# GpSimd normalizes one dense item per iteration of the second stage, in a new written order, with flags kept from the first stage and small weights loaded first

## The chip, the cores and the metric

The kernel runs on one core of a Trainium2 chip. The metric is the device time of one execution in microseconds: median 1626.04 us over three runs, 1622.79 to 1627.17. The profiled execution took 1622.74 us, and its trace spans 1620.8 us.

## The reference

There are 50,000 rows of 128 values, 12,500 edges sorted by their destination, each with two types (one of 5, one of 16), and two graph layers. Every row of the output is a dense function of its own row plus what edges add to the rows that they point to:

```python
h = jnp.maximum(_layernorm(x), 0.0)
x = x + gnn0(h)                 # 5 relations: (h @ Ws[r] + bs[r])[src], mean over the edges of a destination
h = jnp.maximum(_layernorm(x), 0.0)
x = x + gnn1(h)                 # two layers of the following kind

W = jnp.einsum('rb,bio->rio', comp, weight)        # 16 relations from 8 bases
m = jnp.einsum('ni,rio->nro', x, W)[src, et]
m = m / max(count of (et, dst), 1)
x = leaky(layernorm(segment_sum(m, dst) + x @ root + bias) * g + b)   # slope 0.1
```

Only the first 128 of the first layer's output columns are used: relations 0 to 3, 32 columns each.

## The kernel before, in words

The rows are done as 100 dense items of 500 rows (125 partitions by 4), the edges as 25 groups of 500. Five programs, one per engine, are written out by hand; each engine's queue is in order, and semaphores join them. What an engine does within an iteration comes from one string of steps per stage (`ORDER_P`, `ORDER_A`, `ORDER_B`, `ORDER_C`): every engine walks the whole string and issues the instructions of a step that are its own. A letter names a piece of work, a digit its place in that piece, and an apostrophe the second dense item of an iteration.

- X, Y and Z are the thirds of a dense item. X0 takes row statistics (VectorE), X1 the root (ScalarE), X2 the scale and shift (VectorE), X3 the normalize into `nd` (ScalarE, L742), X4 transposes `nd` (TensorE, L914), X5 applies the ReLU on the way back (ScalarE, L749), X6 multiplies (TensorE, L924 and L930). Y and Z do the two dense layers: squares and root on ScalarE (L733, L726), scaling on VectorE (L1176), transposes, the affine step (ScalarE, L754), the leaky step (VectorE, L1181) and the next multiplication; Z6 adds the input (VectorE, L1208).
- C counts edges (first stage). E and G are the edges' first layer, I a gather on GpSimd, L a look-up or coefficient step, U, V, M and N the edge rows and messages of the two later layers, O the scatter into the output.

The stages are P (25 iterations, one dense item each: C and XYZ), A (25 iterations, two dense items and one edge group of the first layer), B (25 iterations, one dense item each and the messages of the second layer) and C (25 iterations, messages of the third layer and the scatter, no dense items). Before P stands a head, in which the weights arrive and are centred: VectorE waits for all loads (`ld_w`), sums 18 blocks of weights (L1219), subtracts the mean (L1221) and prepares the bias rows (L1222 to L1233); TensorE's multiplications wait for that (`w_ready`).

GpSimd's part: in P it writes, per group, the place of each destination into `node_row` (L589); in A it gathers the source rows (four DMAs, L545) and the destination rows (four more) and looks up the sources' places (L606); in B and C it gathers message rows from a table (L663), and in C it also scatters the finished rows (L695). Its program is a loop whose body serves any iteration, so each list of indices is first copied into a fixed buffer: `nowidx` (L551) for gathers, `nowout` (L690) for scatters, `nowrow` (L581) and `nowsrc` (L598) for the other two. A count in a register, waited for by the DMAs, joins a copy and what reads it.

The edges' first layer needs two things per edge: a flag that it has the same destination as the edge before (`cont`, L1280, compared on VectorE from destinations broadcast to all partitions), and a mask of its relation (L1279, from broadcast types). SP loads those inputs two groups ahead, in A. In P the counting step C0 makes the same kind of flags, in scratch, and drops them.

Of the kernel before, what the change touches and what calls it, by code (L numbers as in the profile page):

```python
# [22 lines left out]
ALU = mybir.AluOpType  # L23
# [10 lines left out]
B1 = 8  # L34
# [14 lines left out]
NX = 4  # L49
WIDE = 112  # L50
# [4 lines left out]
def gnn_kernel(nc, x, src, dst_ext, dst_both, et_both, et5, w0, b0, v1, comp1, root1, bias1, g1, be1,  # L55
               v2, comp2, root2, bias2, g2, be2, out):
    ctx = ExitStack()
    with ctx:
# [6 lines left out]
        def dram(name, shape, dt=F32):  # L65
# [8 lines left out]
        coef_dram = dram("coef_dram", [NG * R1 * GE])  # L74
# [13 lines left out]
        blockno = sb("blockno", [128, 1])  # L88
# [4 lines left out]
        wsum = sb("wsum", [128, 18])  # L93
# [20 lines left out]
        found = sb("found", [P, NT])  # L114
        nowrow = sb("nowrow", [P, 2, 2 * TG], I32)
        nowsrc = sb("nowsrc", [P, 2, TG], I32)
        rowsrc = sb("rowsrc", [P, 2, TG], I32)
# [6 lines left out]
        contc, hotc, runc, prodc = (scaled[:, m, :] for m in range(4))  # L124
# [26 lines left out]
        nowidx = sb("nowidx", [P, 2, 2 * TG], I32)  # L151
        nowout = sb("nowout", [P, 2, TG], I32)
# [4 lines left out]
        mask = sb("mask", [128, GE])  # L157
# [27 lines left out]
        ld_idx, ld_w = sem("ld_idx"), sem("ld_w")  # L185
# [3 lines left out]
        w_ready = sem("w_ready")  # L189
# [4 lines left out]
        coef_now, coef_turned, coef_ready = sem("coef_now"), sem("coef_turned"), sem("coef_ready")  # L194
        st_coef = [sem("st_coef0"), sem("st_coef1")]
        ld_coef = [sem("ld_coef0"), sem("ld_coef1")]
        tab_cleared, row_now, row_stored = sem("tab_cleared"), sem("row_now"), sem("row_stored")
        src_now, found_now = sem("src_now"), sem("found_now")
        looked = [sem("looked0"), sem("looked1")]
        slots_ready, dests_ready = sem("slots_ready"), sem("dests_ready")  # L200

        d_x = [sem(f"d_x{r}") for r in range(NX)]
        stats, d_var, d_sd, d_rs, d_norm = (sem("stats"), sem("d_var"), sem("d_sd"), sem("d_rs"), sem("d_norm"))
# [7 lines left out]
        now_ready = sem("now_ready")  # L211
# [9 lines left out]
        cont_ready, msg_ready, agg_ready, agg_T, carried, t_mean = (  # L221
            sem("cont_ready"), sem("msg_ready"), sem("agg_ready"), sem("agg_T"), sem("carried"), sem("t_mean"))
# [11 lines left out]
        out_now = sem("out_now")  # L234
# [55 lines left out]
        def coefs_of(i, r0, n):  # L290
            return coef_dram[bass.ds(i * (R1 * GE) + r0 * GE, n * GE)]
# [58 lines left out]
        def steps_in(text):  # L350
# [4 lines left out]
        ORDER_A = steps_in("G0 E0 Z0 X0 Y0 L0 X1 E1 Z1 Z2 Y1 X2 Y2 Z3 G1 Y3 Z4 X3 E2 Y4 E3 Z5 X4 G2 "  # L355
                           "I0 X5 Z6 Y5 X6 I1 G3 E4 Z0' Z1' L5 Z2' Y0' E5 X0' L6 G4 Z3' E6 X1' Y1' G5 X2' "
                           "Z4' X3' Y2' G6 Y3' Z5' X4' L7 E7 G7 Y4' E8 X5' Y5' Z6' X6'")
# [10 lines left out]
        def _(sp):  # L368
# [19 lines left out]
            for l, (root, v) in enumerate(((root1, v1), (root2, v2))):  # L388
                sp.dma_start(wt[:, l, 0, :], root).then_inc(ld_w, 16)
                sp.dma_start(wt[:, l, 1:9, :], v.rearrange("b i o -> i b o")).then_inc(ld_w, 16)  # L390
            for l, (b, g, be, comp) in enumerate(((bias1, g1, be1, comp1), (bias2, g2, be2, comp2))):
                sp.dma_start(brow[:, l, :], b.partition_broadcast(128)).then_inc(ld_w, 16)
                sp.dma_start(bcol[:, l:l + 1], b.unsqueeze(1)).then_inc(ld_w, 16)
                sp.dma_start(ln[:, 2 * l:2 * l + 1], g.unsqueeze(1)).then_inc(ld_w, 16)
                sp.dma_start(ln[:, 2 * l + 1:2 * l + 2], be.unsqueeze(1)).then_inc(ld_w, 16)
                sp.wait_ge(dve_const, 1)
                sp.dma_start(take[96:96 + R1, 2 + BLK + l * B1:2 + BLK + (l + 1) * B1], comp).then_inc(ld_w, 16)
# [94 lines left out]
            def load_x1(i, q):  # L492
                sp.dma_start(x1b[:, q, :, :], rows_of(x1_dram, 0, i)).then_inc(ld_x1[q], 16)
# [979 lines left out]
```

## Time and profile before

| stretch (us) | what | PE busy | DVE busy | ACT busy | POOL busy | granted clock |
|---|---|---|---|---|---|---|
| 0 to 43 | head | 6.16 | 20.13 | 7.75 | 30.41 | 1.00 |
| 43 to 290 | P | 180.92 | 199.05 | 167.03 | 133.48 | 0.85 |
| 306 to 860 | A | 401.23 | 436.16 | 474.16 | 362.58 | 0.80 |
| 882 to 1226 | B | 323.82 | 312.22 | 225.50 | 161.36 | 0.97 |
| 1226 to 1616 | C | 294.58 | 236.74 | 71.92 | 279.82 | 0.83 |

The profiled execution took 1622.74 us, 1.9 us more than its span of 1620.8 us. PE is TensorE, DVE VectorE, ACT ScalarE, POOL GpSimd. Busy time is that of an engine within the stretch; an engine can be half idle and still set the pace, when its idle time lies between things that only it does. In the rows below, a row of a stretch gives the bounds and the length, then the busy time and the instructions of PE, PE's weight loads, DVE, ACT and POOL, the granted clock, the DMA share and GB/s. A row of a timeline gives the start, the duration, the engine, the line, the operation with its output and inputs, and in brackets the idle time before it and what ended it. A row of waits gives the waiting engine with its tile and line, what it waited for, the sum, the count and the longest. A row of groups gives the busy time and the mean duration in ns, and behind the bar the idle time in front.

### The profile page before, as it was taken

Reading aid. Unit: us, or ns where it says so; the run is one execution under the profiler, and the core shown is the slowest. Engines: PE = TensorE matmul, PEld = TensorE weight load, DVE = VectorE, ACT = ScalarE, POOL = GpSimd, SP = SyncE. Lnnn points to the kernel's source line nnn. Section 1 sums busy time; section 2 is a strip of 40 time slices with the busy share of each in tenths; the row PEclk is TensorE's granted clock in tenths of the full one; section 3 lists DMA queues with packets and bytes.
Section 4 is the critical chain, followed back from the end, with each engine's and each line's share of the span. In section 5 each row is a group of like instructions: output and inputs, shape, how many; then the busy total and the mean of one; then the engine's idle time right before and its main releaser. Section 6 shows DMA issues by size and latency. Waiting matters only on the chain. (4 is left out here: it accounts for less than half of the span.)

```text
span 1620.8 us, 26363 instructions
## 1 busy us (share of the span) xinstructions
PE 1217.5 (75%) x5882; PEld 854.3 (53%) x5882; DVE 1215.2 (75%) x3211; ACT 949.2 (59%) x3701; POOL 987.9 (61%) x888
## 2 busy tenths in 40 slices
PE   1777767577777777777774999999985778778775
PEld 0666656465666565665563566666652334334332
DVE  4778887688777778777773999999984656566563
ACT  1766676488888888888882766777751211211111
POOL 7654455676776666776624644445506777777774
PEclk9888788788887778877786999999997888888787
DMA  4254444455555565656635788888875566666561
GB/s 116 72 97 95 102 97 98 104 156 150 150 152 153 157 154 149 151 148 154 160 108 160 259 279 277 274 274 272 278 243 170 175 206 207 181 215 203 175 218 45
DMA packets 196359, 276.92 MB, mean 171 GB/s; under 512 B 52077, under 2 KB 157416, under 8 KB 189914
## 3 DMA queue, kind: packets, MB, share of 16 engines
q1 hardware_dynamic: 130234, 117.23, 27.1%
q10 hardware_dynamic: 19680, 126.98, 22.8%
q0 software_dynamic: 46400, 32.22, 9.8%
q8 instruction: 16, 0.26, 0.1%
q14 instruction: 29, 0.24, 0.1%
HBM read 198.40 MB, written 77.85 MB: 170 GB/s over the span
## 5 line engine op out<-in xcount | busy, mean ns | idle before, releaser
L1051 PE MATMUL bank<-scaled,wt 128*128 128x500 f32 x800 | 404.7, 627 | 16.3 <-DVE scaled L1376 16.3
L914 PE MATMUL bank<-ident,nd 125*128 125x125 f32 x1200 | 229.8, 327 | 179.2 <-DVE nd L1176 160.1
L663 POOL DMA_INDIRECT gat<-tab,nowidx x200 | 303.7, 1519 | 91.3 <-POOL nowidx L551 45.6
L1376 DVE TENSOR_TENSOR scaled<-fe,coefb 128x1000 f32<-128x1000 f32 x200 | 236.7, 1194 | 135.3 <-PE bank L1051 112.5
L545 POOL DMA_INDIRECT gat<-in_x,nowidx x200 | 253.7, 1269 | 132.4 <-DVE x1e L1337 79.8
L733 ACT ACTIVATE sq_d<-bank 125x128 bf16<-125x128 f32 x800 | 208.9, 275 | 143.0 <-PE bank L930 131.9
L914 PEld LDWEIGHTS bank<-ident,nd 125*128 125x128 f32 x1200 | 162.2, 166 | 240.6 <-DVE nd L1176 120.9
L1051 PEld LDWEIGHTS bank<-scaled,wt 128*128 128x128 f32 x800 | 148.6, 207 | 124.3 <-issue 76.0
L754 ACT ACTIVATE fd<-bank,ln 128x500 f32<-128x500 f32 x200 | 152.2, 761 | 58.3 <-PE bank L914 56.9
L733 ACT ACTIVATE sq_e<-bank 125x128 bf16<-125x128 f32 x300 | 77.4, 268 | 177.9 <-PE bank L919 173.6
L1181 DVE SCALAR_TENSOR_TENSOR zd<-fd 128x500 f32<-128x500 f32 x200 | 134.6, 673 | 55.3 <-ACT fd L754 55.3
L695 POOL DMA_INDIRECT out<-x1b,nowout x100 | 128.3, 1283 | 63.2 <-issue 58.2
L733 ACT ACTIVATION_READ_ACCUMULATOR sq_d<-bank 125x1 f32 x800 | 164.9, 206 | 0.0
L742 ACT ACTIVATE nd<-xin,mv_d 125x128 f32<-125x128 f32 x400 | 163.8, 483 | 1.5 <-DVE mv_d L1171 1.5
L589 POOL DMA_INDIRECT node_row<-nowrow x100 | 134.2, 1342 | 49.6 <-issue 31.3
L754 ACT ACTIVATE te<-bank,ln 128x500 f32<-128x500 f32 x75 | 55.0, 765 | 183.0 <-PE bank L914 183.0
L606 POOL DMA_INDIRECT rowsrc<-node_row,nowsrc x100 | 123.8, 1238 | 32.9 <-issue 24.2
L1176 DVE TENSOR_TENSOR nd<-bank,mv_d 125x512 f32<-125x512 f32 x200 | 138.3, 692 | 6.9
L930 PEld LDWEIGHTS bank<-wt,zd 128*125 128x125 f32 x800 | 136.8, 240 | 5.6
L930 PE MATMUL bank<-wt,zd 128*125 128x128 f32 x800 | 133.5, 323 | 0.0
L924 PE MATMUL bank<-bias,onesb 96*125 96x512 bf16 x225 | 104.3, 463 | 35.4 <-DVE bsum L1233 21.6
L551 POOL COPY nowidx<-sidx 125x4 int32 (+1 forms) x50 | 10.5, 210 | 185.0 <-PE bank L914 101.9
(145 smaller groups left out, 2205.3 us busy)
## 6 DMA issues: line engine op xcount, KB each, us to landing
coefb<-coef_dram ACTq DMA_DIRECT2D x50, 2000.0 KB, 9.7
xin<-in_x ACTq DMA_DIRECT2D x96, 250.0 KB
out<-outr SPq DMA_DIRECT2D x100, 224.0 KB
own_dram<-fo SPq DMA_DIRECT2D x50, 250.0 KB, 9.0
own<-own_dram SPq DMA_DIRECT2D x50, 250.0 KB, 10.1
tab<-ne SPq DMA_DIRECT2D x50, 224.0 KB
tab<-ye SPq DMA_DIRECT2D x50, 224.0 KB
dstb<-in_dst_ext SPq DMA_DIRECT2D x25, 250.5 KB, 4.4
```

Of the source, the lines that this page charges most:

```text
L545: pool.indirect_dma_start(out=gat[:, q, j, :], out_offset=None, in_=x, in_offset=bass.IndirectOffsetOnAxis(ap=nowidx[:, q, j:j + 1], axis= ...
L589: pool.indirect_dma_start(out=node_row, out_offset=bass.IndirectOffsetOnAxis(ap=nowrow[:, q, j:j + 1], axis=0), in_=nowrow[:, q, TG + j:TG ...
L663: pool.indirect_dma_start(out=gat[:, q, j, :], out_offset=None, in_=tab, in_offset=bass.IndirectOffsetOnAxis(ap=nowidx[:, q, j:j + 1], axi ...
L733: t = nc.scalar.activation(sq[:, j, :], b[0:P, j * D:(j + 1) * D], ACT.Square, accum_out=mv[:, j, SUM:SUM + 1])
L742: t = nc.scalar.activation(dst[:, j, :], rows[:, j, :], ACT.Identity, bias=mv[:, j, SHIFT:SHIFT + 1], scale=mv[:, j, INV:INV + 1])
L754: nc.scalar.activation(dst, src_, ACT.Identity, bias=ln[:, 2 * l + 1:2 * l + 2], scale=ln[:, 2 * l:2 * l + 1]).then_inc(done, 1)
L914: t = nc.tensor.transpose(b[:, j * P:(j + 1) * P], rows[:, j, :], ident[0:P, 0:P])
L930: t = nc.tensor.matmul(o, cols[:, e], wt[:, l, 0, :], start=False, stop=last and more is None)
L1051: nc.tensor.matmul(msg_bank[q][:, 0:GE], wt[:, l, 1 + b, :], scaled[:, b % NS, :], start=(b == 0), stop=(b == B1 - 1)).then_inc(m_mm, 1)
L1176: v.tensor_tensor(dst[:, :, :], rows4(b), mv[:, :, INV:INV + 1].to_broadcast([P, TG, D]), ALU.mult).then_inc(done, 1)
L1181: v.scalar_tensor_tensor(dst, t_, SLOPE, t_, ALU.mult, ALU.max).then_inc(done, 1)
L1376: v.tensor_tensor(scaled[:, b % NS:b % NS + PAIR, :], fe[:, q, :].unsqueeze(1).to_broadcast([128, PAIR, GE]), coefb[:, q, b:b + PAIR, :], ...
```

## The change

Four things change together.

1. GpSimd's program is written out for all 25 iterations. Gathers, stores, look-ups and scatters read their lists in place, with no copies. 56 of the 100 look-ups are issued in P, behind all stores, and two per iteration in A; they land in `found` directly.
2. In A, step X3 of an iteration's first dense item is done by GpSimd, as a multiplication and an addition of 125 x 512. The string of steps is a new one. X3 is first in it, and GpSimd's gathers and look-ups follow.
3. C0 keeps its flags, as bf16 in two buffers; SP stores one row of `cont` and four rows of masks per group and broadcasts them back in A (five loads per group). VectorE no longer makes them in A. The first two groups' loads are issued in P.
4. In the head, roots, biases and norms are loaded by ScalarE's queue, and the eight message blocks of each layer later by SP. VectorE centres one block per layer at once and the other eight (`center(1, B1)`) after the look-ups are evaluated, between A and B. `coef_dram` is stored by relation rather than by group, so that a load of coefficients has one piece per relation and partition. `x1b` is loaded in two pieces of 112 and 13 partitions.

```diff
-            def gather_x(i, k, q, j0):
-                for j in range(j0, j0 + TG):
-                    pool.indirect_dma_start(
-                        out=gat[:, q, j, :], out_offset=None, in_=x,
-                        in_offset=bass.IndirectOffsetOnAxis(ap=nowidx[:, q, j:j + 1], axis=0),
-                    ).then_inc((g_s if j < TG else g_d)[q], 16)
+            def every_group(body):
+                for i in range(NG):
+                    body(i, i // 2, i % 2)
+            def gather(i, q, j, tab, idx, done):
+                pool.indirect_dma_start(
+                    out=gat[:, q, j, :], out_offset=None, in_=tab,
+                    in_offset=bass.IndirectOffsetOnAxis(ap=idx, axis=0),
+                ).then_inc(done[q], 16)
...
+            def normalize(i, item):
+                n, _, _, _, r = item
+                wide = lambda c: mv_d[:, :, c:c + 1].to_broadcast([P, TG, D])
+                pool.wait_ge(d_rs, 2 * (n + 1))
+                pool.wait_ge(d_hT, n)
+                nc.gpsimd.tensor_tensor(nd[:, :, :], xin[:, r, :, :], wide(INV), ALU.mult).then_inc(d_half, 1)
+                pool.wait_ge(d_half, i + 1)
+                nc.gpsimd.tensor_tensor(nd[:, :, :], nd[:, :, :], wide(SHIFT), ALU.add).then_inc(d_pooled, 1)
...
             def scatter(i, k, q):
-                reuse(pool, st_out[q], 16 * TG * k)
-                done = counted(pool, out_reg)
-                pool.wait_ge(slots_ready, 1)
-                nc.gpsimd.tensor_copy(nowout[:, q, :], column(tidx, i)[:, 0:TG]).then_inc(out_now, 1)
-                pool.wait_ge(slots_ready, 1)
-                pool.wait_ge(out_now, done)
-                pool.wait_ge(m_out, done)
+                pool.wait_ge(m_out, i + 1)
...
-            dve.wait_ge(ld_w, 16 * 19)
+            dve.wait_ge(ld_w, 16 * 15)
+            own_step(center(0, 1))
...
+            dve.wait_ge(ld_v, 32)
+            center(1, B1).then_inc(v_ready, 1)
...
-                elif j == 1:
-                    dve.wait_ge(ld_e[q], (k + 1) * 32)
-                    v.tensor_scalar(mask[:, :], et5b[:, q, :], blockno[:, :], None, ALU.is_equal)
-                    v.tensor_tensor(grp(cont, i, GE), dstb[:, q, 1:GE + 1], dstb[:, q, 0:GE], ALU.is_equal
-                                    ).then_inc(cont_ready, 1)
...
             def load_coefs(i, q, l):
-                act.dma_start(coefb[:, q, :, :].rearrange("p b e -> p (b e)"),
+                act.dma_start(coefb[:, q, :, :],
                               coefs_of(i, l * B1, B1).partition_broadcast(128)).then_inc(ld_coef[q], 16)
```

The string of A begins `G0 E0 Z0 X0 Y0 L0 X1 E1 ...` before and `X3 Z2 X0 E0 G0 I0 Z0 Y2 ...` now.

GpSimd's queue in C, one pass of the loop before (`gat` is the gathered message rows, `x1b` the finished rows of a group, ISA a wait or a register instruction):

```order
L551 ISA [waits slots_ready,m_gT1]
L551 COPY nowidx<-sidx 125x4
L277 ISA
L663 DMA gat<-tab,nowidx 125x128 [waits now_ready,idx_split]
L663 DMA gat<-tab,nowidx 125x128 x3
L273 REGISTER_ALU
L277 ISA [waits st_out0]
L690 ISA [waits slots_ready]
L690 COPY nowout<-tidx 125x4
L695 DMA out<-x1b,nowout 50000x128 [waits m_out,out_now,slots_ready]
L695 DMA out<-x1b,nowout 50000x128 x3
```

The same place now, two passes:

```order
L549 DMA gat<-tab,sidx 125x128 [waits m_gT0,slots_ready]
L549 DMA gat<-tab,sidx 125x128 x3
L643 DMA out<-x1b,tidx 50000x128 [waits m_out]
L643 DMA out<-x1b,tidx 50000x128 x3
L549 DMA gat<-tab,sidx 125x128 [waits m_gT1,slots_ready]
L549 DMA gat<-tab,sidx 125x128 x3
```

Both copies, their waits (`now_ready`, `out_now`) and the counts are gone; four gathers and four scatters are left, with the same two waits on other engines (`m_gT`, a free buffer, and `m_out`, the finished rows).

GpSimd's queue in A before, from a look-up to the gathers of a group (`gat` here is source and destination rows of the input):

```order
L613 ISA [waits looked0]
L613 COPY found<-rowsrc 125x4
L277 ISA
L606 DMA rowsrc<-node_row,nowsrc 125x1 [waits src_now,idx_split]
L606 DMA rowsrc<-node_row,nowsrc 125x1 x3
L598 ISA [waits idx_ready,found_now]
L598 COPY nowsrc<-gidx 125x4
L277 ISA
L545 DMA gat<-in_x,nowidx 125x128 [waits now_ready,s_norm1,idx_split]
L545 DMA gat<-in_x,nowidx 125x128 x3
L545 DMA gat<-in_x,nowidx 125x128 [waits t_x11,idx_split]
L545 DMA gat<-in_x,nowidx 125x128 x3
```

Now, one iteration:

```order
L571 TENSOR_TENSOR nd<-xin,mv_d 125x512 [waits d_hT,d_rs]
L573 TENSOR_TENSOR nd<-nd,mv_d 125x512 [waits d_half]
L549 DMA gat<-in_x,gidx 125x128 [waits s_norm0,idx_ready] x4
L549 DMA gat<-in_x,gidx 125x128 [waits t_x10,idx_ready] x4
L587 DMA found<-node_row,gidx 125x1 [waits row_stored] x2
```

Two instructions of work stand in front of the gathers, waiting for VectorE's scale (`d_rs`) and for TensorE to have read the item before (`d_hT`); copies, casts and two of four look-ups are gone.

SP's queue in the head before, from the input tiles on:

```order
L375 DMA xin<-in_x 125x512 x4
L389 DMA wt<-in_root 128x128
L390 DMA wt<-in_v 128x8x128
L389 DMA wt<-in_root 128x128
L390 DMA wt<-in_v 128x8x128
L392 DMA brow<-in_bias 128x128
L393 DMA bcol<-in_bias 128x1
L394 DMA ln<-in_g 128x1
L395 DMA ln<-in_be 128x1
L397 DMA take<-in_comp 16x8 [waits dve_const]
```

The same queue now:

```order
L375 DMA xin<-in_x 125x512 x4
L388 DMA w0t<-in_w 128x4x32
L391 DMA b0t<-in_b 32x1 x4
L395 DMA dstb<-in_dst_both 32x501 [waits pool_const]
L395 DMA dstb<-in_dst_both 32x501 x2
L398 DMA et5b<-in_et_both 32x500 x3
L400 DMA et5b<-in_et 32x500
L406 DMA take<-in_comp 16x8 [waits dve_const]
L407 DMA wt<-in_v 128x8x128
L406 DMA take<-in_comp 16x8
L407 DMA wt<-in_v 128x8x128
```

The two large loads (`in_v`) have moved behind the loads of the first counting step, and roots, biases and norms to the front of ScalarE's queue.

## Rows read from the trace of the kernel before

**Rows 1.** The table of stretches: stages A, B and C.

```profile
306.00:860.00 554.00, 401.23 (x2345) 333.98 (x2345) 436.16 (x1588) 474.16 (x1844) 362.58 (x350) 0.80 0.57 147
...
882.00:1226.00 344.00, 323.82 (x1557) 203.36 (x1557) 312.22 (x652) 225.50 (x902) 161.36 (x123) 0.97 0.79 260
1226.00:1616.00 390.00, 294.58 (x850) 149.28 (x850) 236.74 (x300) 71.92 (x275) 279.82 (x242) 0.83 0.58 182
```

**Rows 2.** VectorE's timeline in A: the same step ten iterations apart.

```profile
579.71 0.67 DVE L1181 SCALAR_TENSOR_TENSOR zd<-fd 128x500 f32<-128x500 f32 x1
...
801.59 0.67 DVE L1181 SCALAR_TENSOR_TENSOR zd<-fd 128x500 f32<-128x500 f32 x1
```

**Rows 3.** The waits in A (322 to 832 us, 23 iterations).

```profile
POOL gat L545 <- DVE x1e L1337: 75.6, 22, 3.7
...
DVE mv_d L1165 <- ACT mv_d L726: 73.3, 23, 3.3
```

**Rows 4.** GpSimd's timeline in C.

```profile
1314.42 0.20 POOL L690 COPY nowout<-tidx 125x4 int32 x1
...
1389.19 1.35 POOL L663 DMA_INDIRECT gat<-tab,nowidx  x1 [0.30 <-issue]
...
1391.75 2.08 POOL L695 DMA_INDIRECT out<-x1b,nowout  x1 [1.00 <-issue]
...
1398.35 0.19 POOL L551 COPY nowidx<-sidx 125x4 int32 x1
1399.47 1.24 POOL L663 DMA_INDIRECT gat<-tab,nowidx  x1 [0.93 <-POOL nowidx L551]
...
1576.30 0.54 POOL L690 COPY nowout<-tidx 125x4 int32 x1
```

**Rows 5.** GpSimd's groups in C (1240 to 1600 us).

```profile
L663 POOL DMA_INDIRECT gat<-tab,nowidx x88 | 128.5, 1461 | 40.7 <-POOL nowidx L551 20.5 <-issue 18.9 <-DVE x1b L1407 1.2
L695 POOL DMA_INDIRECT out<-x1b,nowout x93 | 120.0, 1290 | 56.3 <-issue 56.3
```

**Rows 6.** VectorE's timeline in C.

```profile
1391.54 2.30 DVE L1376 TENSOR_TENSOR scaled<-fe,coefb 128x1000 f32<-128x1000 f32 x2
...
1403.56 0.69 DVE L1407 TENSOR_TENSOR x1b<-x1b,bank 125x512 f32<-125x512 f32 x1 [1.03 <-PE bank L919]
```

**Rows 7.** ScalarE's groups in A (322 to 832 us): the normalize.

```profile
L742 ACT ACTIVATE nd<-xin,mv_d 125x128 f32<-125x128 f32 x184 | 75.3, 483 | 0.0
```

**Rows 8.** VectorE's groups in A (322 to 832 us).

```profile
L1176 DVE TENSOR_TENSOR nd<-bank,mv_d 125x512 f32<-125x512 f32 x93 | 64.3, 692 | 3.2
...
L1280 DVE TENSOR_TENSOR cont<-dstb 128x500 int32 (+1 forms) x23 | 15.4, 672 | 0.0
L1279 DVE TENSOR_SCALAR mask<-et5b,blockno 128x500 f32<-128x500 int32 x23 | 10.3, 448 | 0.0
```

**Rows 9.** The timeline of the head.

```profile
4.15 0.40 POOL L536 TENSOR_SCALAR_AFFINE_SELECT anti<-anti 128x128 f32<-128x128 f32 x1
...
4.75 4.94 SPq L389 DMA_DIRECT2D wt<-in_root  x1
...
23.38 2.55 DVE L1219 TENSOR_REDUCE wsum<-wt 128x18 f32<-128x2304 f32 x1 [12.39 <-DMA b0t<-in_b]
...
26.18 2.56 DVE L1221 TENSOR_TENSOR wt<-wt,wsum 128x2304 f32<-128x2304 f32 x1
...
35.42 0.69 PE L924 MATMUL bank<-bias,onesb 96*125 96x512 bf16 x1 [21.60 <-DVE bsum L1233]
```

**Rows 10.** GpSimd's groups in A (322 to 832 us).

```profile
L545 POOL DMA_INDIRECT gat<-in_x,nowidx x176 | 222.3, 1263 | 119.9 <-DVE x1e L1337 75.6 <-issue 44.4
L606 POOL DMA_INDIRECT rowsrc<-node_row,nowsrc x96 | 117.6, 1225 | 26.9 <-issue 23.2 <-POOL found L613 3.7
```

**Rows 11.** VectorE's timeline between A and B.

```profile
881.74 2.31 DVE L1376 TENSOR_TENSOR scaled<-fe,coefb 128x1000 f32<-128x1000 f32 x2 [20.53 <-ACT fe L749]
```

**Rows 12.** VectorE's timeline between P and A.

```profile
294.69 0.48 DVE L1279 TENSOR_SCALAR mask<-et5b,blockno 128x500 f32<-128x500 int32 x1 [5.30 <-DMA et5b<-in_et]
```

More of the change, by code:

```diff
@@ L420, in pass_p @@
                     load_count(i + 1, 1 - q)
+                if type(i) is not int or i > 0:
+                    if is_last(i):
+                        sp.wait_ge(cnt_hot, i)
+                    store_runs(i - 1, 1 - q)
+                if type(i) is int and i == 3:
+                    sp.wait_ge(st_first, 64)
+                    load_edges(0, 0)
+                    load_edges(1, 1)
                 ((last, _, _),) = steps_p(i, k, q, four)
@@ L633, in pass_a @@
+            for i in range(2):
+                for j in range(TG):
+                    gather_source(i, 0, i, j)
+                for j in range(TG):
+                    gather_dest(i, 0, i, j)
+            every_group(store_rows)
+            for t_ in range(EARLY * TG):
+                look_up(t_)
             def pass_a(i, k, q):
@@ L755, in affine, with dense @@
                                      scale=ln[:, 2 * l:2 * l + 1]).then_inc(done, 1)
-            def dense(x_, steps):
+            def dense(x_, steps, first=None):
                 kind, j, sub = x_
@@ L766, in dense @@
                 elif (kind, j) == ("X", 3):
+                    if first is not None:
+                        if sub == 0:
+                            return
+                        act.wait_ge(d_hT, n - 1)
                     normalize(nd, xin[:, r, :, :], mv_d, d_rs, n, d_norm)
@@ L933, in rows_out, with dense @@
                 return t
-            def dense(x_, steps):
+            def dense(x_, steps, first=None, pooled=0):
                 kind, j, sub = x_
@@ L1080, in one @@
                         if x_[0] in "XYZ":
-                            dense(x_, steps_b(i, k, q, four))
+                            dense(x_, steps_b(i, k, q, four), None, NG)
                         elif x_[0] in "MN":
@@ L1181, in leaky, with dense @@
                 v.scalar_tensor_tensor(dst, t_, SLOPE, t_, ALU.mult, ALU.max).then_inc(done, 1)
[L1183 removed]
+            def dense(x_, steps_, first=None):
                 kind, j, sub = x_
@@ L1193, in dense @@
                 elif (kind, j) == ("X", 2):
+                    if first is not None and sub == 1:
+                        dve.wait_ge(d_pooled, first + 1)
                     scale_and_shift(mv_d, d_sd, n, d_rs)
```

279 lines of the change are left out of this document (116 added, 163 removed).

## The prediction

> **What bounds the kernel now.** I read the stages first, from the table of stretches [rows 1]: a first stage to 290 us, the second (A) to 860, the third (B) to 1226, the fourth (C) to 1616. Each row gives the busy time of every engine beside the length and the granted clock, and the reader is to see that no two stages have the same limit. In B, TensorE is busy 324 of 344 us at a clock of 0.97. B is TensorE's, and nothing done to GpSimd there can shorten it. In A no engine is full. An iteration lasts 22.19 us: the same Leaky-ReLU row stands at 579.71 and at 801.59, ten iterations later [rows 2]. Scaled by 22.19/554, ScalarE is busy 19.0 us of an iteration, VectorE 17.5, TensorE 16.1 (at a clock of 0.80), GpSimd 14.5. So ScalarE is the fullest, at 86%, and the rest of the period is handing over: VectorE waits 73.3 us for roots from ScalarE and GpSimd 75.6 us for the new edge rows [rows 3], each over 23 iterations. In C, GpSimd's timeline decides [rows 4]: four gathers, a copy of the scatter's indices and a wait of 1.00 us behind it, four scatters, a copy of the next gather's indices and 0.93 us behind that, and again. Over the stage GpSimd's gathers and scatters wait for their own issue and copies and, in all, 1.2 us for VectorE [rows 5]. The copy of the scatter's indices stands at 1314.42 and, 17 periods later, at 1576.30: 15.40 us each.
>
> **Stage C.** The change drops both copies and their waits. A gather is 1.461 us and a scatter 1.290 on average [rows 5], with 0.30 us of issue before each [rows 4]: 4 x 1.76 + 4 x 1.59 = 13.4 us. What is late next is the addition that a scatter waits for: it ends at 1404.25 [rows 6], 13.7 us after the end of the last gather of the pass before (1389.19 + 1.35 in [rows 4]), and GpSimd would now be there 13.4 us after that end. So the period becomes about 13.6 rather than 13.4, and 1.8 us go in each of 17 periods, 31 us. Some four further passes at the beginning and the end run under mixed limits; I take 2 us each, 8 us. C gives 39 us. Bounds: 25, if TensorE's waits for landing gathers stretch by half of the gain; 48, if the shorter loop also removes the long scatter of 2.08 us [rows 4].
>
> **Stage A.** Three things change. ScalarE loses one normalize of two, four activations of 0.483 us [rows 7], which overlap a little back to back, 1.6 us. VectorE loses the comparisons for the mask and for the run flags, 0.448 + 0.672 = 1.1 us [rows 8]. GpSimd gains two tensor-tensor instructions of 125 x 512 per iteration, loses its copies and casts and keeps two of four look-ups. No row shows a GpSimd tensor-tensor. VectorE's of that shape takes 0.692 us [rows 8], which I take as the lower end; GpSimd's select over 128 x 128 takes 0.40 [rows 9], and four times that for four times the columns is 1.6, the upper end. I take 1.2, halfway. GpSimd then needs 8 x (1.263 + 0.30) + 2 x (1.225 + 0.30) + 2 x 1.2 = 17.95 us [rows 10], ScalarE 19.0 - 1.6 = 17.4, VectorE 17.5 - 1.1 = 16.4, TensorE at most 16.1. If the fullest engine stays as badly used as today, at 86%, the period is 17.95/0.86 = 20.9; laid out by hand with the same durations and a full clock the new order closes at 18.65, ScalarE never idle for more than 0.7 us. I take 19.7, between the two: the order removes the wait for edge rows from the head of GpSimd's pass and takes an instruction out of the X chain of ScalarE, but TensorE gets a gap at the start of an iteration after which its clock may be the lower of its levels. Over 24 periods 2.5 us each are 60 us. Bounds: 85 (18.65), and 15 (21.5).
>
> The normalize stands first in GpSimd's pass, and behind it are queued eight gathers and two look-ups. They fill buffers for the iteration after next, so a normalize that waits for VectorE's scale pushes them by what it waits, and only then TensorE's next transpose. SP issues five loads per iteration instead of two, for fewer bytes; its queue is not on the path.
>
> The Trainium skill speaks against this part: "GPSIMD Engine Reference", section 4.1 (Engine selection), has elementwise work with two inputs on VectorE, since GpSimd is about twice as slow. No run here shows it yet. By that rule the two would take an estimated 4 x 0.692 = 2.8 us rather than 2.4, and GpSimd 18.3 us of an iteration, which leaves my 19.7 where it is.
>
> **Head.** VectorE stands still for 12.39 us until 23.38, when the last small weight has landed, and TensorE's next multiplication starts at 35.42 [rows 9]. SP's issue list is what delays the loads: the second root matrix, behind the large load of the message weights, holds SP for 4.94 us. Now the big weights go last, and the small ones are issued from ScalarE's queue, which is idle. I take the landing at 14 us, as the input tiles issued before them must drain first. VectorE then needs 12.0 us less the centring of 16 of 18 blocks, (2.55 + 2.56) x 16/18 = 4.5, so 7.5: TensorE starts at 21.5 to 22 instead of 35.42, 13.5 us sooner. Bounds: 8 (loads land at 19) and 17. The 4.5 us come back between A and B, where VectorE stands still for 20.53 us until the first gathered rows have come through [rows 11], and cost nothing unless the centring starts over 15 us late.
>
> **Between the stages.** At the first stage's end VectorE waits 5.30 us for edge types, then makes the mask and the flags, 0.48 + 0.67 [rows 8, 12]; these loads now come during the first stage. 6.4 us go, of which I take 6, because coefficients are worked out right behind them (bounds 0 and 6.5). The first gathers of B and C lose a copy and its wait, 0.2 + 0.9 us, twice: 2.2 us. In the first stage I count nothing: two small stores more per iteration, by SP, and 56 look-ups that GpSimd does while the dense items run. GpSimd issues 16 + 100 + 56 DMAs there, at 1.53 to 1.56 us with the issue by [rows 10], and is through at about 275 us, before its first normalize is due; with that cover gone it is up to 6 us. In B nothing, with a bound of +37: the coefficient load becomes 1024 pieces rather than 128, and after a load of 1024 pieces SP's next issue took 4.94 us in the head [rows 9]. ScalarE issues an input load soon behind; with TensorE 94% busy, 0 to 1.5 us per iteration could be lost.
>
> **Sum.** 13.5 + 6 + 60 + 2.2 + 39 = 121 us off the profiled execution's 1622.74 us: 1502. The median of the runs, 1626.04, is 3.3 us above that execution, so the forecast is 1505.
>
> **Rivals.** First: A hardly gets shorter, because TensorE's half clock behind its gap, or a late normalize, holds the X chain; period 21.6, 14 us instead of 60, total 1551. For it: the granted clock is 0.80 already, and the new order gives TensorE one more gap. Against: ScalarE loses 1.6 us of the fullest row.
>
> Second: B loses 1 us per iteration to ScalarE's blocked queue, 25 us, total 1530. For it: the 4.94 us in the head. Against: ScalarE is busy only 226 of 344 us in B, so part of such a stall is idle time today.
>
> Third: VectorE and GpSimd get in each other's way. The scatter of 2.08 us in C [rows 4] lies beside two multiplications of two operands on VectorE, from 1391.54 to 1393.84 [rows 6]; the mean scatter takes 1.29 [rows 5]. If the two normalize instructions and VectorE's two-operand work exclude each other in A, 2.4 us go onto VectorE's 16.4 and its waits, and the period is 20.6: total 1527. The Trainium skill has a lock of this kind ("SBUF — State Buffer", section Who interferes with whom); no row of before shows a GpSimd instruction of this sort.
>
> Fourth, on the other side: GpSimd bounds A and bounds it above today's 22.19. Its pass is 15.55 us of DMAs plus two normalize instructions, so each needs 3.3 us for today's period, and 4.6 for a period of 24.7, at which A's loss of 61 us eats all other gains. Beyond that the kernel is slower: at 5.5 us each the period is 26.6, total 1671. Against: 4.6 is nearly three times the upper end from the rows.
>
> **How the numbers follow.** My forecast has a chance of 0.50, the first rival 0.20, the second 0.10, the third 0.14, the fourth 0.06. The range takes 1465 (A at its best bound, C at 48, the head at 16) to 1575 (21.5 in A, C at 25, head 8, and 6 us lost in B); the first three rivals lie inside, so what is left out is the slow case and the ends of all bounds together. Apart from a difference of 0.3%, 5 us, which is about what a measurement of this kernel can tell from no change, the sign hangs on the fourth rival alone: faster 0.92, same 0.02 (A near 24.7 us), slower 0.06.
>
> **What would show it.** In C: no copies on GpSimd, eight DMAs per period of 13.6 us; a longer period with GpSimd waiting for the addition, or TensorE for gathers, shows the bound elsewhere. In A: the distance of the same row over ten iterations, 197 us; GpSimd's tensor-tensor near 1.2 us; ScalarE's idle small. In the head: TensorE's first multiplication behind the bias at about 22. In B: TensorE as full as before, at 94% or more of the stage, and no idle time of ScalarE behind an issue. A result above 1580 would mean that A did not shorten, one below 1460 that the order does more than its fullest engine allows.

## The result, and the profile after

The changed kernel takes 1584.84 us, the median of four runs (1577.09 to 1589.32); before, measured beside it, 1625.58 us. The ratio is 0.9746 with a 95% interval of 0.9705 to 0.9787: faster by 41 us. The forecast was 1505, its range 1465 to 1575. The direction was right and the time lay outside the range. The span of the profiled execution fell from 1620.8 to 1582.9 us, by 37.9.

VectorE runs one scan per group in each stage (25 in P, A, B and C). The starts of those 100 scans cut both traces at the same places, and the cuts add up to the spans:

| stretch, by VectorE's scans | before | after | difference | forecast |
|---|---|---|---|---|
| start to the first scan of P | 45.83 | 37.40 | -8.4 | -13.5 |
| P, first to last scan | 235.03 | 248.77 | +13.7 | 0 |
| to the first scan of A | 24.10 | 18.76 | -5.3 | -6 |
| A | 530.41 | 526.43 | -4.0 | -60 |
| to the first scan of B | 59.73 | 55.70 | -4.0 | -1.1 |
| B | 311.40 | 320.68 | +9.3 | 0 |
| to the first scan of C | 36.58 | 34.32 | -2.3 | -1.1 |
| C | 356.77 | 320.05 | -36.7 | -39 |
| behind the last scan | 20.95 | 20.79 | -0.2 | 0 |
| sum | 1620.80 | 1582.90 | -37.9 | -121 |

So C came as forecast and gave almost all of the gain. A gave nearly nothing, P and B got longer, the head gave less. The stages in the table of stretches after the change (bounds, length, busy us of PE, its weight loads, DVE, ACT and POOL, granted clock, DMA share, GB/s), cut at those scans:

```profile
37.40:286.17 248.77, 170.91 (x1019) 147.02 (x1017) 191.85 (x555) 160.93 (x633) 186.87 (x138) 0.84 0.47 94
304.93:831.36 526.43, 382.19 (x2256) 327.60 (x2255) 428.95 (x1486) 423.28 (x1673) 349.60 (x281) 0.83 0.53 139
887.06:1207.74 320.68, 312.19 (x1518) 195.85 (x1519) 300.64 (x630) 220.41 (x876) 139.01 (x88) 1.00 0.86 264
1242.06:1562.11 320.05, 263.80 (x811) 131.28 (x812) 225.54 (x287) 68.21 (x263) 239.12 (x180) 0.90 0.76 218
```

The second row answers to the first of [rows 1], whose stretch takes in a part of the transition to B. Over 16 whole iterations in the middle of A the same columns read, before:

```profile
391.66:746.61 354.95, 259.03 (x1522) 215.80 (x1521) 281.58 (x1024) 304.69 (x1185) 247.89 (x241) 0.81 0.59 152
```

and after:

```profile
389.30:742.63 353.33, 258.26 (x1520) 221.87 (x1520) 287.61 (x992) 284.75 (x1121) 239.41 (x193) 0.83 0.54 141
```

Per iteration ScalarE's busy time fell from 19.0 to 17.8 us (forecast 17.4). VectorE's did not fall to the forecast 16.4 but rose from 17.6 to 18.0. Over 15 periods in the middle of A the distance between scans is 22.07 us, against 22.18: the fullest engine lost work, and the time stayed.

**C.** GpSimd's timeline there, which answers to [rows 4] (start, duration, engine, line, operation, and in brackets the idle time before it and what ended it):

```profile
1366.26 1.23 POOL L549 DMA_INDIRECT gat<-tab,sidx  x1 [0.30 <-issue]
...
1373.05 1.22 POOL L643 DMA_INDIRECT out<-x1b,tidx  x1 [0.30 <-issue]
...
1379.34 1.23 POOL L549 DMA_INDIRECT gat<-tab,sidx  x1 [0.30 <-issue]
...
1383.99 1.47 POOL L549 DMA_INDIRECT gat<-tab,sidx  x1 [0.30 <-issue]
1387.35 1.26 POOL L643 DMA_INDIRECT out<-x1b,tidx  x1 [1.90 <-DVE x1b L1376]
```

No copies; gathers and scatters follow each other at 0.30 us. One pass takes 13.08 us (1366.26 to 1379.34), and then a scatter waits 1.90 us for the addition: the pass is now shorter than the way from gather to addition, as the forecast had it. The mean period over C is 320.05/24 = 13.3 us, by alternating distances of 10 to 12 and 14 to 17.

**A.** GpSimd's groups over 23 iterations, which answer to [rows 10] (busy us, mean ns, idle time before):

```profile
L549 POOL DMA_INDIRECT gat<-in_x,gidx x180 | 221.6, 1231 | 52.0 <-issue 52.0
L587 POOL DMA_INDIRECT found<-node_row,gidx x44 | 66.2, 1506 | 13.4 <-issue 12.5 <-PE bank L873 0.9
L573 POOL TENSOR_TENSOR nd<-nd,mv_d 125x512 f32<-125x512 f32 x23 | 24.1, 1047 | 1.8
L571 POOL TENSOR_TENSOR nd<-xin,mv_d 125x512 f32<-125x512 f32 x23 | 24.0, 1041 | 95.4 <-DVE mv_d L1135 95.4
```

A tensor-tensor takes 1.04 us, less than the 1.2 that I took, and GpSimd waits 4 us per iteration for VectorE's scale: it does not bound the iterations in the middle of A. The waits of ten iterations, 560 to 781 us (engine, tile, line, what it waited for, sum, count, longest), answer to [rows 3]:

```profile
POOL nd L571 <- DVE mv_d L1135: 42.4, 10, 4.5
PE bank L873 <- DVE nd L1140: 42.1, 20, 3.0
...
ACT sq_d L681 <- DVE outr L1174: 14.2, 10, 1.6
```

The last row is new. ScalarE's squares have nothing to do with `outr`, the sum that VectorE makes in Z6. The chain of waits (start, us, what) shows how it gets there:

```profile
626.90 0.69 DVE outr L1174
627.61 0.06 ACTq L732
627.75 0.29 ACTq L732
628.04 0.05 issue
628.09 1.15 ACT sq_d L681 x8
```

Line 732 of the changed kernel (L780 before) issues the load that refills an input buffer. It stands in step Z0, in ScalarE's own queue, and waits until VectorE's Z6 of the item before has read the buffer. In the old order Z6 stands well ahead of Z0'. In the new one the string reads `X0' Z0' Z2' Y0' G4 X1' G5 Z6`: Z0' and with it the wait comes first, and the squares Y0' are queued behind it.

### The profile page after: what moved, and what is told of

It is laid out like the page before. It is cut to its first block, busy times and chain, and to the rows that moved or that the text cites. A ratio compares the mean times of both kernels' runs of the same rounds, so it can differ in the third digit from the quotient of the medians.

```text
span 1582.9 us, 26033 instructions
## 1 busy us (share of the span) xinstructions
PE 1201.6 (76%) x5882; PEld 852.0 (54%) x5882; DVE 1226.9 (78%) x3160; ACT 918.5 (58%) x3601; POOL 1004.4 (63%) x763
## 4 chain that ended last, share of the span: by engine, by line
PE 26%; POOL 22%; issue 16%; DVE 13%; ACT 11%; DMA 11%; ACTq 1%; POOLq 0%; DVEq 0%; SPq 0%
PE bank L1016 9%; POOL node_row L579 7%; PE bank L873 7%; DMA xin<-in_x 6%; POOL gat L549 5%; PE bank L889 5%; POOL found L587 5%; DMA gat<-tab,sidx 4%; POOL out L643 4%; ACT sq_d L681 4%; PE bank L878 3%; ACT ne L690 2%; ACT nd L690 2%; PE bank L883 1%; DVE st_d L1119 1%
## 5 line engine op out<-in xcount | busy, mean ns | idle before, releaser
L549 POOL DMA_INDIRECT gat<-tab,sidx x200 | 297.6, 1488 | 249.5 <-PE bank L873 128.8
L1016 PE MATMUL bank<-scaled,wt 128*128 128x500 f32 x800 | 396.4, 616 | 16.7 <-DVE scaled L1345 16.7
L873 PE MATMUL bank<-ident,nd 125*128 125x125 f32 x1200 | 219.2, 320 | 232.6 <-DVE nd L1140 191.5
L549 POOL DMA_INDIRECT gat<-in_x,gidx x200 | 246.9, 1234 | 62.4 <-issue 57.7
L702 ACT ACTIVATE fd<-bank,ln 128x500 f32<-128x500 f32 x200 | 147.0, 760 | 56.3 <-PE bank L873 55.7
L643 POOL DMA_INDIRECT out<-x1b,tidx x100 | 127.8, 1278 | 61.8 <-DVE x1b L1376 33.3
L587 POOL DMA_INDIRECT found<-node_row,gidx x100 | 142.8, 1428 | 37.5 <-issue 31.9
L579 POOL DMA_INDIRECT node_row<-tidx x100 | 134.0, 1340 | 43.6 <-issue 43.6
L690 ACT ACTIVATE nd<-xin,mv_d 125x128 f32<-125x128 f32 x300 | 122.6, 481 | 1.5 <-DVE mv_d L1135 1.5
L674 ACT ACTIVATE mv_d<-mv_d,epst 125x4 f32<-125x4 f32 x300 | 87.6, 301 | 47.4 <-DVE mv_d L1124 33.2
## 6 DMA issues: line engine op xcount, KB each, us to landing
coefb<-coef_dram ACTq DMA_DIRECT2D x50, 2000.0 KB, 11.9
```

What stands on the lines that cost most here:

```text
L549: pool.indirect_dma_start(out=gat[:, q, j, :], out_offset=None, in_=tab, in_offset=bass.IndirectOffsetOnAxis(ap=idx, axis=0),).then_inc(do ...
L579: pool.indirect_dma_start(out=node_row, out_offset=bass.IndirectOffsetOnAxis(ap=tidx[:, i, j:j + 1], axis=0), in_=tidx[:, i, TG + j:TG + j ...
L587: pool.indirect_dma_start(out=found[:, t_:t_ + 1], out_offset=None, in_=node_row, in_offset=bass.IndirectOffsetOnAxis(ap=gidx[:, i, j:j + ...
L643: pool.indirect_dma_start(out=out, out_offset=bass.IndirectOffsetOnAxis(ap=tidx[:, i, j:j + 1], axis=0), in_=x1b[:, q, j, :], in_offset=No ...
L690: t = nc.scalar.activation(dst[:, j, :], rows[:, j, :], ACT.Identity, bias=mv[:, j, SHIFT:SHIFT + 1], scale=mv[:, j, INV:INV + 1])
L702: nc.scalar.activation(dst, src_, ACT.Identity, bias=ln[:, 2 * l + 1:2 * l + 2], scale=ln[:, 2 * l:2 * l + 1]).then_inc(done, 1)
```

## The experiments

Each is the changed kernel with one edit, unless said. Stretches are those of the table above.

**One semaphore for each of the first two stores of flags.**

```diff
-        st_first = sem("st_first")
+        st_first = [sem("st_first0"), sem("st_first1")]
...
                         elif i > 1:
-                            dve.wait_ge(st_first, 64)
+                            dve.wait_ge(st_first[q], 32)
```

The stores count on the semaphore of their buffer, and SP's own wait for both stores names both.

> The changed kernel, but the first two stores of run flags count on a semaphore each, so that the third counting step waits for the store of its own buffer alone. Theory (the third pass of the first stage loses its time to the wait for both stores): the distance between the second and the third scan of the counting falls from 18.4 us to about 10, the other distances stay, and the whole span is 8 us shorter, 1575. Rival (the scan was late for its loads, and the wait only came last): the distance stays at 15 us or more and the span at 1580 or more.

VectorE's counting step in the third pass of P, after the change and in this experiment:

```profile
63.93 0.68 DVE L1219 TENSOR_TENSOR contb<-dstb 128x500 bf16<-128x500 int32 x1 [8.87 <-DMA mask_dram<-hotb]
```

```profile
54.93 0.68 DVE L1219 TENSOR_TENSOR contb<-dstb 128x500 bf16<-128x500 int32 x1 [0.15 <-DMA mask_dram<-hotb]
```

The wait falls from 8.87 to 0.15 us, the distance from the second to the third scan from 18.4 to 9.9, P from 248.8 to 238.0. The theory holds. The step needed the store of group 0, whose buffer it overwrites, but it waited for two stores, and the second is issued by SP one pass later, behind the output rows. It leaves 3 us of P's 13.7 unexplained. The one run took 1572.65 us.

**Coefficients by group again.**

```diff
-            return coef_dram[r0:r0 + n, bass.ds(i * GE, GE)]
+            return coef_dram[bass.ds(i * (R1 * GE) + r0 * GE, n * GE)]
...
```

The store and the load of coefficients follow this layout.

> The changed kernel with the coefficients stored by group again, so that a load of them is 128 pieces of 16000 B, not 1024 of 2000 B. Theory (the input tiles of the third stage land late behind the many pieces): from the first to the last scan of the third stage the time falls from 320.7 us to about 311, as before the change; VectorE's 9.8 us of waits for input tiles in that stage fall to 1 or 2; the fourth stage is within 3 us. Rival (the waits come from the other changed traffic, the x1 or own loads, or from the order of arrival): 319 us or more, waits still there.

VectorE's wait for input tiles in B (900 to 1200 us), after the change and in this experiment:

```profile
DVE st_d L1119 <- DMA xin<-in_x: 9.8, 10, 1.8
```

```profile
DVE st_d L1119 <- DMA xin<-in_x: 4.2, 6, 1.3
```

B falls to 314.3 us: 6.4 of the 9.3. The transition from A to B rises from 55.7 to 62.0, though: GpSimd issues the first gathers as early as in the changed kernel, 27.6 us behind A's last scan, and VectorE idles longer until their rows have come through, after the change and in this experiment:

```profile
872.94 2.31 DVE L1345 TENSOR_TENSOR scaled<-fe,coefb 128x1000 f32<-128x1000 f32 x2 [10.11 <-ACT fe L697]
```

```profile
877.44 2.31 DVE L1345 TENSOR_TENSOR scaled<-fe,coefb 128x1000 f32<-128x1000 f32 x2 [15.95 <-ACT fe L697]
```

Pieces of 2000 B delay the input tiles in B, pieces of 16000 B the first gathers ahead of it, and the two cancel: one run each, 1580.6 against 1582.9 us of span. The other runs bear this out: in those with the change's pieces of 2000 B, B took 319.2 to 323.4 us and the transition 53.4 to 58.9; with pieces of 16000 B, B took 313.5 to 316.5. ScalarE's issue was not what blocked, as my second rival had it: its coefficient issues take 0.4 us, its issues of input loads 0.3.

**The edges' scale and shift first.**

```diff
... (in ORDER_A)
-X4 X2 X1 E1 I1 E2 Y0
+X4 X1 E1 I1 E2 X2 Y0
...
```

> The changed kernel with one step moved in the second stage: the edges' scale and shift now precedes the dense item's on VectorE, so that it no longer starts while GpSimd's normalize reads. Theory A (the clock sets the period): VectorE's second scale and shift falls from 1.01 us to 0.17, but the period only goes from 22.2 to 21.5 or more. Theory B (the two engines exclude each other, and this is what the gain was lost to): the period falls by the 0.85 us or more, to 21.3 or less, 20 us over the stage.

In the changed kernel VectorE's second scale and shift, four numbers per partition, lies beside GpSimd's normalize:

```profile
618.11 1.04 POOL L571 TENSOR_TENSOR nd<-xin,mv_d 125x512 f32<-125x512 f32 x1 [4.45 <-DVE mv_d L1135]
...
618.16 1.01 DVE L1135 SCALAR_TENSOR_TENSOR mv_s<-mv_s 125x4 f32<-125x4 f32 x1
```

It takes 1.01 us in place of 0.17. In the experiment:

```profile
613.38 0.17 DVE L1135 SCALAR_TENSOR_TENSOR mv_s<-mv_s 125x4 f32<-125x4 f32 x1
...
615.07 1.05 POOL L573 TENSOR_TENSOR nd<-nd,mv_d 125x512 f32<-125x512 f32 x1
...
615.43 1.23 DVE L1304 TENSOR_TENSOR x1e<-gat,mean 125x512 f32<-125x512 f32 x1
```

The small instruction is free again, and now the addition of edge rows, two operands from SBUF, starts beside GpSimd's second instruction, which ends at 616.12, and takes until 616.66: 1.23 in place of 0.69. The period goes from 22.07 to 21.39 us and A from 526.4 to 516.0. This lies between the two theories' numbers. The exclusion is real, and this edit moves it rather than removes it: that is worth 0.7 of the 2.4 us by which the period missed the forecast, so it is not the whole of what the gain was lost to.

**Extra multiplications to hold TensorE's clock.**

```diff
+                    if (kind, j) == ("Z", 2):
+                        busy(6 if sub == 0 else 3)
```

`busy(m)` issues m multiplications of constants into an unused bank; their results are not used.

> The changed kernel with nine extra multiplications of constants per iteration on TensorE in the second stage, six ahead of the first and three ahead of the second Z2 step, where TensorE waits for VectorE; their results are not used. Theory A (TensorE drops to the lower clock after its gaps, and the slow transposes and multiplications behind them are on the loop): the granted clock in the stage goes from 0.81 to 0.95 or more and the period from 22.2 to 19.5 or less, 65 us over the stage. Theory B (the loop runs through ScalarE and VectorE, TensorE's speed is hidden): the clock rises, the period stays within 0.5 us of 22.2.

The stretch of A after the change, and in this experiment:

```profile
321.00:831.00 510.00, 371.71 (x2208) 318.79 (x2206) 415.57 (x1435) 412.68 (x1625) 335.94 (x271) 0.83 0.54 141
```

```profile
321.00:830.00 509.00, 398.06 (x2458) 321.75 (x2456) 422.02 (x1455) 419.31 (x1655) 333.51 (x271) 0.90 0.54 143
```

The granted clock rises from 0.83 to 0.90, the period falls to 21.53 us, A to 517.4. Neither theory has its numbers: the clock did not reach 0.95, and 0.5 us per period is a part of the loss, not the loss. ScalarE's wait for `outr` stayed at 1.4 us per iteration in this run and in the one with the scale and shift first.

**The reload behind the squares.**

```diff
                 elif (kind, j) == ("Y", 0):
                     squares(D1, sq_d, mv_d1, d_y, n, d_sq, d_sd1)
+                    if first is not None and sub == 1:
+                        reload(steps[sub][THIRD["Z"]])
```

`reload` is the wait and the load that stood in Z0; Z0 keeps them for the first item.

> The changed kernel, but in the second stage ScalarE issues the reload of an input buffer for the second item behind the squares Y0', not in Z0' ahead of them, so that its wait for VectorE's Z6 (1.4 us per iteration) no longer stands before the squares. Theory C (the new order put this wait into the loop): ScalarE's wait for outr goes and the period falls from 22.1 us to 21.0 or less. Rival (the squares are late in any case, or the wait moves to the normalize behind them): 21.7 us or more.

Over the same 560 to 781 us no wait of ScalarE for `outr` is left among the rows, and the largest are these:

```profile
PEld bank L879 <- issue: 44.4, 15, 3.9
PE bank L879 <- DVE nd L1146: 43.2, 22, 3.7
...
POOL nd L571 <- DVE mv_d L1141: 24.3, 11, 5.3
```

The period is 20.47 us, from 22.07, and A takes 488.0 us: 38.4 less than with the change, 42.4 less than before. The theory holds, and one wait placed later is worth as much as all of C. The wait was 1.42 us per iteration, the period fell by 1.60. Over 16 iterations in the middle of A:

```profile
380.86:708.53 327.67, 237.12 (x1520) 201.23 (x1520) 285.26 (x992) 283.39 (x1121) 249.22 (x192) 0.87 0.58 152
```

The clock rose as well, to 0.87, but that is not the gain: the extra multiplications brought it to 0.90 and gave 0.5 us. The one run took 1529.36 us; of that, 12 us are C, which took 308.0 in it and 313.7 to 323.0 in the other experiments.

**The first item's normalize on ScalarE, in the new order.**

```diff
-        ORDER_A = steps_in("X3 Z2 X0 E0 G0 I0 Z0 Y2 X4 X2 X1 E1 I1 E2 Y0 ...
+        ORDER_A = steps_in("Z2 X0 E0 G0 I0 Z0 Y2 X4 X2 X1 X3 E1 I1 E2 Y0 ...
```

> The changed kernel with the first item's normalize on ScalarE again, right behind its scale and shift in the new order, and none on GpSimd. If GpSimd's normalize is worth ScalarE's 1.6 us, the period rises from 22.1 to 23 us or more. If it is worth nothing, because it costs VectorE 0.85 us and ScalarE is not the limit, the period is between 21.5 and 22.5.

The period is 23.11 us, A 551.7: GpSimd's normalize is worth 1.0 us per period in this order, 25 us over the stage, though VectorE pays 0.85 us for it. (Where X3 stands in the string is my choice; another place may cost less.) In this form the new order without GpSimd's part is slower than the old one, 23.11 against 22.18. GpSimd's wait for edge rows is back, at 7.8 us per iteration:

```profile
POOL gat L549 <- DVE x1e L1293: 78.4, 10, 8.5
```

**Two moves together, and four.** The scale and shift first with the reload behind the squares:

> Both moves of the second stage together: the edges' scale and shift ahead of the dense item's, and the reload behind Y0'. If both lie on one loop, their gains add: 0.7 us of the first and what the reload alone gives. If they lie on two branches that take turns, the gain is that of the larger alone.

The period is 20.42 us, against 20.47 with the reload alone: the 0.7 us are gone. All four edits (both moves, the split semaphore, the extra multiplications):

> Four edits together: a semaphore for each of the first two stores of flags, the edges' scale and shift first, the reload behind Y0', and the nine extra multiplications on TensorE. Sum of what the single ones gave: 10.8 us in the first stage, 10.5 and 9.0 in the second, and the reload's. If they add: 1552 us or less, faster than the changed kernel by 2% or more. If the edits of the second stage share one loop with a second one close behind it: about 1560.

1536.46 us, ratio to before 0.9472 (0.9452 to 0.9492), period 20.41 us. The stretches of the two, without and with the extra multiplications:

```profile
321.00:790.00 469.00, 349.87 (x2192) 292.09 (x2191) 404.34 (x1429) 405.24 (x1615) 341.68 (x270) 0.88 0.57 152
```

```profile
321.00:790.00 469.00, 388.88 (x2400) 318.03 (x2397) 404.11 (x1427) 404.98 (x1612) 337.41 (x269) 0.88 0.56 152
```

Added up, the single gains would be 68.7 us, to 1516; 48.4 came. With the reload's wait gone, the scale and shift placed first is worth nothing. The clock is 0.88 in both stretches: the extra multiplications did not raise it here, so what a higher clock would be worth in this order is not shown. Why the 0.7 and 0.5 us of the single edits do not come on top of the reload's is open. VectorE and ScalarE are busy for 86% of this period.

**The two repairs that count.** The split semaphore and the reload:

> The changed kernel with two repairs: a semaphore for each of the first two stores of flags, and the reload of an input buffer behind Y0' in the second stage; neither the moved scale and shift nor the extra multiplications. If the second stage's other two edits are worth nothing once the reload's wait is gone, the second stage takes about 488 us, as with the reload alone, and the kernel 1529 - 11 = 1518 us; if they still help, it is above the 1536 us of the four together.

1538.57 us, ratio 0.9469 (0.9443 to 0.9494). The second stage took 487.8 us, as with the reload alone; the total of 1518 did not come, since I had added to one run with a short C. Within the intervals this is the kernel with four edits.

**The first layer's small loads ahead of three input tiles** (with the two repairs):

```diff
-            for r in range(NX):
-                load_x(r, r)
+            load_x(0, 0)
...
+            for r in range(1, NX):
+                load_x(r, r)
```

> The two repairs, and in the head SP issues the first layer's weights and biases (w0t, b0t) behind the first input tile, not behind all four. Theory (the small loads wait in SP's queue behind the input tiles): VectorE's last wait in the head ends at 15 us or less instead of 18.8, and TensorE's first multiplication behind the bias starts at 23.5 or less instead of 27.0. Rival (they wait for bandwidth, or ScalarE's loads are the late ones): 25.5 or more.

The end of VectorE's last wait in the head, and TensorE's first multiplication behind the bias, after the change and in this experiment:

```profile
18.77 0.42 DVE L1185 TENSOR_REDUCE wsum<-wt 128x2 f32<-128x256 f32 x1 [5.28 <-DMA b0t<-in_b]
...
26.99 0.69 PE L883 MATMUL bank<-bias,onesb 96*125 96x512 bf16 x1 [10.67 <-DVE bsum L1202]
```

```profile
13.82 0.41 DVE L1192 TENSOR_REDUCE wsum<-wt 128x2 f32<-128x256 f32 x1
...
21.58 0.69 PE L890 MATMUL bank<-bias,onesb 96*125 96x512 bf16 x1 [4.85 <-DVE bsum L1209]
```

The sum starts 4.9 us earlier and waits for nothing; TensorE starts 5.4 us earlier. The theory holds. Of that, 4.2 us are left at the first scan, 31.99 against 36.23 with the two repairs. The one run took 1539.64 us all the same; what takes the gain back stands under the last experiment.

**Coefficients by group, the second load late** (with the two repairs):

```diff
             load_coefs(0, 0, 0)
-            load_coefs(1, 1, 0)
...
                 messages(("N", 1, 0), (0, 0, 0), l)
+                if l == 0:
+                    load_coefs(1, 1, 0)
```

> The two repairs, coefficients by group as before the change (128 pieces of 16000 B), and the second load of them issued only when the first group's gathered rows have come back. The layout alone gave 6.4 us in the third stage and took 6.3 between the second and the third. Theory (the large pieces of two loads hold up the first gathers): the transition is back at 56 us or less, from 62, with the third stage still at 315 or less. Rival (one load is enough to hold them up): the transition stays at 60 or more.

The transition is 53.5 us, B 316.5: the gathers are free again (53.4 us with the two repairs and the small pieces). Theory right, with B 1.5 us above its number. The one run took 1535.44 us.

**All four repairs:**

> All four repairs that changed their own stretch: the split semaphore, the reload behind Y0', the first layer's small loads ahead of three input tiles, and coefficients by group with the second load of them late. From the stretches of the single runs: 4 us in the head and 3 to 6 in the third stage below the kernel with the first two repairs (median 1538.6), so 1528 to 1532 us. If the fourth stage's spread between runs (308 to 323 us) covers it, it cannot be told from 1538.6.

1536.43 us (six runs, 1530.89 to 1541.01), ratio to before 0.9448 (0.9421 to 0.9474). It can't be told from the kernel with two repairs. The head (31.3 us to the first scan) and B (313.5) have their gains, but A took 498.3 us with the same period in its middle, 20.46. The 10 us lie between A's first two scans: 27.3 us, against 19.4 with the two repairs. GpSimd's first normalize in A and the first transposes behind it, with the two repairs and with all four:

```profile
300.36 1.06 POOL L571 TENSOR_TENSOR nd<-xin,mv_d 125x512 f32<-125x512 f32 x1
...
302.94 1.10 PE L879 MATMUL bank<-ident,nd 125*128 125x125 f32 x4 [1.78 <-POOL nd L573]
```

```profile
305.41 1.06 POOL L572 TENSOR_TENSOR nd<-xin,mv_d 125x512 f32<-125x512 f32 x1
...
307.64 1.10 PE L881 MATMUL bank<-ident,nd 125*128 125x125 f32 x4 [10.35 <-POOL nd L574]
```

TensorE waits 10.35 us there, and GpSimd waits for nothing: it goes from its last early look-up into the normalize. Its list in P, 16 gathers, 100 stores and 56 look-ups, is through at 300.3 us with the two repairs, at 305.4 with all four and at 312.1 in the changed kernel. So once the head and P are shorter, A starts when GpSimd is through; in the run with the head's loads moved TensorE waited 13.4 us at this place. This is read from the traces: no run has fewer early look-ups.

## Why the prediction was wrong

**Stage A is the step that failed**: 56 of the 83 us that the span fell short. The prediction said: "laid out by hand with the same durations and a full clock the new order closes at 18.65, ScalarE never idle for more than 0.7 us", and took 19.7. Nothing in that working counts a DMA issue that stands in ScalarE's queue with a wait of its own, for VectorE's Z6. It idles ScalarE for 1.4 to 1.6 us in every iteration, and the reload experiment shows that this wait is worth 38 us of the 56 that A fell short. I followed where each instruction moved and not what each wait, moved along with its step, was now queued in front of. The remaining distance, 20.47 against 19.7, is 18 us over the stage. A period of 19.7 asked 91% of an engine with 17.95 us; VectorE and ScalarE show 87 and 86% with the wait gone, as the fullest engine did before (17.95/0.86 = 20.9). Which waits make up that rest is open.

A term of the sum was mis-sized too: VectorE's 16.4 us per iteration, which measured 18.0 (17.8 with the wait gone). The small instruction beside GpSimd's normalize brought 0.84 us back, which the sum had not counted. The two comparisons were counted at 1.1; with the normalize back on ScalarE VectorE is busy 17.2 us, only 0.4 below the 17.6 of before.

The first rival came closest to A's time (21.6, measured 22.07) for other reasons. The clock is a part while the wait is there (0.5 us). A late normalize of GpSimd's is not it: in the middle of A no wait of TensorE's for GpSimd is among the rows, and its largest are for VectorE.

**The price of GpSimd's tensor-tensor** lay between the bounds, 1.04 us, and the fourth rival is refuted. The Trainium skill ("GPSIMD Engine Reference", section 4.1, Engine selection) says about twice VectorE's time; here it is 1.04 against 0.69, one and a half times. Giving the normalize back to ScalarE cost 25 us. Whether it would be better off on VectorE, which is as full as ScalarE, no run here shows.

**The third rival's mechanism exists**: 1.01 us in place of 0.17, and 1.23 in place of 0.69 beside the other instruction. The small instruction, started 0.05 us behind GpSimd's, ended at 619.17, GpSimd's at 619.15. That one waits for the other to end agrees with the Trainium skill ("SBUF — State Buffer", section Who interferes with whom). Moving it away gained 0.7 us per period with the reload's wait there, and nothing once that was gone. What the exclusion costs in all is not shown, since the normalize meets VectorE's two-operand work in every run that has it on GpSimd; the 20.6 us forecast were never tested as such.

**The first stage** was set at nothing, "two small stores more per iteration, by SP". That counted the stores and not the wait that the change adds behind them: a counter for two stores where one was needed, 10.8 us. A wait with a constant has to be read for what the constant asks for. The same paragraph had GpSimd "through at about 275 us", at 1.53 to 1.56 us for each of 172 DMAs. They took 1.76 on average, and it was through at 312.1. TensorE waited 1.7 us for it in the changed kernel, and more as the repairs shortened what had covered it.

**B** was set at nothing with a bound of 37, and the second rival named ScalarE's blocked queue. The size fits, +9.3, and the mechanism is another: input tiles land late behind the small pieces (6.4 us, by the layout experiment). In the same experiment the small pieces are worth 6.3 us ahead of B, which the prediction did not count.

**The head** gave 8.4 of 13.5 us, inside its bounds of 8 and 17. The step "I take the landing at 14 us, as the input tiles issued before them must drain first" was low by 4.8, and the experiment shows that the tiles were the reason: with one tile in front, the loads are there by 13.8.

**C and the transition from P to A** were right: 36.7 us of 39, with the late addition as the next bound, and 5.3 of 6. The other two transitions gave 4.0 and 2.3 us where 1.1 each was forecast.

The lower end of the range is mis-added: its three bounds lie 36.5 us below 1505, at 1468 and not 1465. Nothing hangs on it.

## What to carry to other kernels

When an order of steps is rewritten, lay out the waits with the instructions, DMA issues in compute queues above all: a refill that waits for a consumer stops everything queued behind it on that engine. Move such an issue to where its condition already holds. And when a stage loses work on its fullest engine but not time, look for a wait between two engines whose tiles have nothing to do with each other. Work that is free because a longer stage covers it comes due when that stage gets shorter: add up its queue with the price that the trace of that stage shows.

## What the runs showed of the hardware that I had not expected

A VectorE instruction of 125 x 4 with two SBUF operands took 1.01 us beside a GpSimd tensor-tensor of 125 x 512, and 0.17 us alone. Loads of the same 2 MB in 1024 pieces rather than 128 landed in a median of 11.9 us in place of 9.5 (the layout experiment), and still let the gathers ahead of B through 6 us sooner. Four issues of tiny loads (`b0t`) held SP for 4.16 us where four input tiles went ahead of them, 2.47 where one did.
